# Two-layer cross attention: packed setup loads, a reordered setup, a strip-wise query-bias row, and another engine for the last two tiles' affine step

**Profile.** The page is one execution under the profiler, slowest core; times in us unless marked ns, Lnnn a source line. Parts: engine busy times, 40 slices in busy tenths (PEclk is TensorE's granted clock), DMA queues, the critical chain, the costliest instruction groups (busy, mean ns, idle before and its releaser), DMA issues.

```text
span 397.9 us, 8212 instructions
## 1 busy us (share of the span) xinstructions
PE 384.1 (97%) x2688; PEld 354.8 (89%) x2688; DVE 296.4 (74%) x648; ACT 311.9 (78%) x1367; POOL 288.6 (73%) x284
## 2 busy tenths in 40 slices
PE   8999999999999999999999999999999999999993
PEld 6686979999999989999999889999999889999983
DVE  6573778788687777876887687868887777787874
ACT  2465666999988748999898558998979569989982
POOL 8285169579965896689865896688955895789864
PEclk9999999999999999999999999999999999999998
DMA  6981981116460170228440170137440330322001
GB/s 208 398 283 69 337 276 74 63 67 142 111 217 34 30 283 15 65 65 202 135 153 15 53 263 14 68 108 172 129 156 2 89 119 20 122 77 79 27 15 41
DMA packets 29580, 47.71 MB, mean 120 GB/s; under 512 B 10465, under 2 KB 22626, under 8 KB 29538
## 3 DMA queue, kind: packets, MB, share of 16 engines
q1 hardware_dynamic: 28816, 46.45, 36.2%
q10 hardware_dynamic: 722, 0.74, 0.5%
HBM read 40.44 MB, written 6.74 MB: 119 GB/s over the span
## 4 chain that ended last, share of the span: by engine, by line
PE 75%; DVE 8%; ACT 7%; POOL 3%; DMA 3%; SPq 2%; issue 1%; POOLq 0%; DVEq 0%; ACTq 0%
PE bank L352 21%; PE bank L353 21%; PE bank L354 20%; PE bank L516 8%; DMA fs<-in_wv 3%; ACT attn L722 2%; PE bank L428 1%; ACT fs L753 1%; PE bank L462 1%; PE bank L380 1%; POOL xrow L1220 1%; POOL fs L1206 1%; PE bank L416 1%; SPq L307 1%; ACT kh_all L694 1%
## 5 line engine op out<-in xcount | busy, mean ns | idle before, releaser
L753 ACT ACTIVATE fs<-fs,negmax 128x77 f32<-128x77 f32 x496 | 172.4, 354 | 17.0 <-DVE negmax L990 12.5
L1206 POOL TENSOR_TENSOR fs<-fs,rsum 128x616 f32<-128x616 f32 x62 | 75.6, 1219 | 52.8 <-DVE rsum L1001 52.8
L753 ACT ACTIVATION_READ_ACCUMULATOR fs<-fs,negmax 128x1 f32 x496 | 95.7, 193 | 0.0
L1200 POOL TENSOR_TENSOR fs<-fs,rb 128x1232 f32<-128x1232 f32 x32 | 90.9, 2848 | 0.0
L352 PE MATMUL bank<-vo_hi,pt_hi 128*128 128x256 f32 x310 | 89.6, 289 | 0.0
L353 PE MATMUL bank<-vo_lo,pt_hi 128*128 128x256 f32 x310 | 86.7, 280 | 0.0
L354 PE MATMUL bank<-vo_hi,pt_lo 128*128 128x256 f32 x310 | 86.6, 280 | 0.0
L985 DVE SCALAR_TENSOR_TENSOR fs<-fs,bank 128x462 f32<-128x462 f32 (+1 forms) x96 | 55.4, 578 | 30.7 <-PE bank L354 28.5
L352 PE MATMUL bank<-g_hi,x1T_hi 128*128 128x462 f32 (+1 forms) x192 | 71.8, 374 | 0.0
L353 PE MATMUL bank<-g_lo,x1T_hi 128*128 128x462 f32 (+1 forms) x192 | 67.1, 349 | 0.0
L354 PE MATMUL bank<-g_hi,x1T_lo 128*128 128x462 f32 (+1 forms) x192 | 66.9, 348 | 0.0
(11 more groups left out here) (169 smaller groups left out, 761.5 us busy)
## 6 DMA issues: line engine op xcount, KB each, us to landing
fs<-in_fside SPq DMA_DIRECT2D x32, 616.0 KB, 4.0
xT_sb<-in_xT SPq DMA_DIRECT2D x4, 1024.0 KB, 6.7
out<-work SPq DMA_DIRECT2D x32, 128.0 KB, 1.8
rb<-rb_rows SPq DMA_DIRECT2D x4, 616.0 KB, 5.6
xrow<-in_x SPq DMA_DIRECT2D x4, 512.0 KB, 5.2
xrow<-in_x SPq DMA_DIRECT2D x4, 384.0 KB, 3.2
blk_v_hi<-vh_parts SPq DMA_DIRECT2D x8, 154.0 KB, 4.6
blk_v_lo<-vh_parts SPq DMA_DIRECT2D x8, 154.0 KB, 4.9
```

What stands on the lines that cost most here:

```text
L753: ins = nc.scalar.activation(e, e, ACT.Exp, bias=negmax[:, s % 2, h:h + 1], accum_out=sums[:, s % 2, h:h + 1])
L1200: g_.tensor_tensor(f_slot(s), f_slot(s), rb1[:, :], ALU.add).then_inc(f_biased, 1)
L1206: g_.tensor_tensor(p, p, rsum[:, s % 2, h0:h1].unsqueeze(2).broadcast_to([P, h1 - h0, KEYS]), ALU.mult).then_inc(probs_ready, 1)
```

**Timings so far.**

- median of three runs: 398.83 us
- profiled execution: 399.74 us, span 397.9 us
- TensorE busy (matmul, weight load): 97%, 89% of the span
- VectorE, ScalarE, GpSimd busy: 74%, 78%, 73%
- chain that ended last, by engine: PE 75%, DVE 8%, ACT 7%, POOL 3%, DMA 3%

**Reference program.**

```python
# layer 0 (one head, residual, gate)
q = x @ Wq.T + bq;  k = ctx @ Wk.T + bk;  v = ctx @ Wv.T + bv
out = softmax(q @ k.T) @ v
s = out @ (W1 + W2 + W3).T + b1 + b2 + b3
x1 = x + gamma * out * sigmoid(s)
# layer 1 (16 heads, bias added twice, residual, layer norm)
qh, kh, vh = heads(x1 @ wq + bq), heads(ctx @ wk + bk), heads(ctx @ wv + bv)
w = softmax(qh / 8 @ kh.T + 2 * fside)
y = merge(w @ vh) @ wo + bo + x1
result = (y - mean(y)) / sqrt(var(y) + 1e-6) * ln_g + ln_b
```

**Change tried.**

- The host stores the setup weights (and `x`, `wqT`, `wo`) so that each partition's part is contiguous; context and key weights of layer 0 come in one transfer, `Wq` and `Wv` in one, `W1` to `W3` in one. `gamma` becomes a column of `cols`; the bias rows go to 77 partitions; the layer-norm rows and the transposed `x` of the first batch are issued later.
- The fills `vT0` move behind `m` and `rb0`. The `vvs` fills are biased in PSUM by VectorE, rounded from PSUM by ScalarE, and subtracted from PSUM by VectorE, with no copy in SBUF.
- The bias row `rb1` puts four groups of heads in four strips of 32 output partitions; it comes after four `vh` fills, no longer two, and is stored by four transfers.
- The affine end of tiles 6 and 7 of the last batch is on VectorE; before, tile 6 had its normalisation on ScalarE and its affine end on GpSimd.

```diff
-SETUP = kT0 x2, vT0 x2, m x2, rb0, vvs x4, kh x8, vh x2, rb1, vh x6
+SETUP = kT0 x2, m x2, rb0, vT0 x2, vvs x4, kh x8, vh x4, rb1, vh x4
```

```diff
 # SyncE
-            sp.dma_start(cT_sb, cT.rearrange("(c p) n -> p c n", p=P)).then_inc(ld_ctx, 16)
-            sp.dma_start(wk0_sb, wk0T.rearrange("(c p) n -> p c n", p=P)).then_inc(ld_wk0, 16)
-            sp.dma_start(wv0_sb, wv0T.rearrange("(c p) n -> p c n", p=P)).then_inc(ld_wv0, 16)
-            sp.dma_start(wq0_sb, wq0.rearrange("(c p) n -> p c n", p=P)).then_inc(ld_wq0, 16)
-            for i, w in enumerate((w1T, w2T, w3T)):
-                sp.dma_start(w123[:, i, :].rearrange("p (c n) -> p c n", c=DC), w.rearrange("(c p) n -> p c n", p=P)).then_inc(ld_w123, 16)
+            sp.dma_start(rb1[:, 0:DC * AK + DC * D], ctx_wk0).then_inc(ld_ctx_wk0, 16)
+            sp.dma_start(work[:, DC * D:3 * DC * D], wqv0).then_inc(ld_wqv0, 16)
+            sp.dma_start(xrow[:, 0:3 * DC * D], w123).then_inc(ld_w123, 16)
             sp.dma_start(wk_sb, wk.rearrange("(c p) n -> p c n", p=P)).then_inc(ld_wk, 16)
             sp.dma_start(wv_sb, wv.rearrange("(c p) n -> p c n", p=P)).then_inc(ld_wv, 16)
-            load_xT(0)
-            sp.dma_start(wqT_sb[:, :, :], wqT.rearrange("(c p) n -> p c n", p=P)).then_inc(ld_w1, 16)
+            sp.dma_start(wqT_sb[:, :, :].rearrange("p c n -> p (c n)"), wqT).then_inc(ld_w1, 16)
+            sp.dma_start(ln_gb[:, :, :], rows[R_LNG:R_LNB + 1, :].partition_broadcast(P)).then_inc(ld_ln, 16)
             sp.wait_ge(w_lo_ready, 2)
...
+            sp.wait_ge(*evacuated(FILL_OF["vvs", NB - 1]))
+            load_xT(0)
             sp.wait_ge(wsum_ready, 2)
 # TensorE, rb1
-                        for pr in range(PAIRS):
-                            ins = mm(dst[0:HEADS, 0:AK], bq_blk[:, pr * HEADS:(pr + 1) * HEADS], kh_all[:, pr, :], start=pr == 0, stop=pr == PAIRS - 1)
+                        for i in range(STRIP_PAIRS):
+                            for g in range(STRIPS):
+                                pr = g * STRIP_PAIRS + i
+                                ins = mm(dst[g * STRIP:(g + 1) * STRIP, 0:AK], bq_blk[:, pr * STRIP:(pr + 1) * STRIP], kh_all[:, pr, :],
+                                         start=i == 0, stop=i == STRIP_PAIRS - 1)
 # ScalarE, vvs
-                        act.wait_ge(*evacuated(i))
-                        copy(vvs_hi[0:KEYS, n * BANK:(n + 1) * BANK], vvs_raw[n % 2]).then_inc(vvs_hi_ready, 1)
+                        act.wait_ge(vvs_biased, n + 1)
+                        act.wait_ge(vvs_chain, 2)
+                        copy(vvs_hi[0:KEYS, n * BANK + D:(n + 1) * BANK], ps[i % 8][0:KEYS, D:2 * D])
+                        nc.scalar.mul(vvs_hi[0:KEYS, n * BANK:n * BANK + D], ps[i % 8][0:KEYS, 0:D], small[0:KEYS, 0:1]).then_inc(vvs_hi_ready, 1)
 # VectorE, vvs_split and last_tile
-                v.tensor_tensor(vvs_lo[0:KEYS, n * BANK:(n + 1) * BANK], vvs_raw[n % 2],
-                                vvs_hi[0:KEYS, n * BANK:(n + 1) * BANK], ALU.subtract).then_inc(vvs_lo_ready, 1)
+                v.scalar_tensor_tensor(out=lo[:, 0:D], in0=src[0:KEYS, 0:D], scalar=small[0:KEYS, 0:1], in1=hi[:, 0:D],
+                                       op0=ALU.mult, op1=ALU.subtract)
+                v.tensor_tensor(lo[:, D:2 * D], src[0:KEYS, D:2 * D], hi[:, D:2 * D], ALU.subtract).then_inc(su_dve, 1)
...
-                end_norm()
+                end_affine(0, 6)
+                end_sum()
+                end_affine(1, 7)
 # GpSimd, last_tile
-                rstd_of(b, s - 1)
                 ln_affine(b, s - 2)
-                ln_affine(b, s - 1)
-                end_rstd()
+                end_rstd(s - 1)
+                end_rstd(s)
```

More of the change, by code:

```diff
@@ L39 @@
 PW = 2 * KEYS
+STRIP = 32
+STRIPS = P // STRIP
+STRIP_PAIRS = PAIRS // STRIPS
+STRIP_HEADS = HEADS // STRIPS
 AK = NB * KEYS
@@ L67, with build @@
 assert SCALE == 0.125 and CH == PT_FILLS[-1][1]
-C_BK0, C_BV0, C_BQ0, C_BQ1, C_BK1, C_BV1 = 0, 2, 4, 6, 14, 22
-NCOLS = 30
+C_BK0, C_BV0, C_BQ0, C_BQ1, C_BK1, C_BV1, C_GAMMA = 0, 2, 4, 6, 14, 22, 30
+NCOLS = 31
 R_B1, R_B2, R_B3, R_LNG, R_LNB = range(5)
-def build(nc, x, xT, cT, fside, wq0, wk0T, wv0T, w1T, w2T, w3T, wqT, wk, wv, wo, cols, rows, bo, gamma, ident_in, out, rb_dram, v_dram):
-    x_v = x.rearrange("(b t p) d -> p b t d", b=NB, t=TILES)
+def build(nc, x, xT, ctx_wk0, wqv0, w123, fside, wqT, wk, wv, wo, cols, rows, bo, ident_in, out, rb_dram, v_dram):
+    x_v = x.rearrange("p (b t d) -> p b t d", b=NB, t=TILES)
     xT_v = xT.rearrange("(c p) n -> p c n", p=P)
@@ L92, in build @@
         kh_all = sb("kh_all", [P, PAIRS, AK])
-        bq_blk = sb("bq_blk", [P, PAIRS * HEADS])
+        bq_blk = sb("bq_blk", [P, PAIRS * STRIP])
         m_all = sb("m_all", [P, DC, (NB - 1) * KEYS + P])
@@ L144, in build @@
         wv_sb = fs_slots[:, DC:2 * DC, 0:HEADS * DK]
-        w123 = xrow[:, 0:3 * DC * D].rearrange("p (w n) -> p w n", w=3)
+        w123_sb = xrow[:, 0:3 * DC * D].rearrange("p (w n) -> p w n", w=3)
         wsum = attn[:, 0:DC * D]
@@ L150, in build @@
         cT_hi, cT_lo = (t[:, :, :].rearrange("p i n -> p (i n)")[:, 0:DC * AK].rearrange("p (c n) -> p c n", c=DC) for t in (aT_hi, aT_lo))
[L151 to L154, removed]
+        wk0_sb = rb1[:, DC * AK:DC * AK + DC * D].rearrange("p (c n) -> p c n", c=DC)
+        wq0_sb = work[:, DC * D:2 * DC * D].rearrange("p (c n) -> p c n", c=DC)
+        wv0_sb = work[:, 2 * DC * D:3 * DC * D].rearrange("p (c n) -> p c n", c=DC)
         kT0 = [xrow[:, 3 * DC * D:3 * DC * D + AK], attn[:, DC * D + P:DC * D + P + AK]]
-        vT0 = [blk_k[:, 3 * D:3 * D + AK], rb1[:, DC * AK + DC * P:DC * AK + DC * P + AK]]
+        vT0 = [blk_k[:, c * AK:(c + 1) * AK] for c in range(DC)]
         wo_raw = fs_slots[:, 0:DC, 0:HEADS * DK]
@@ L159, in build @@
                      for j in range(PAIRS)] for x1T, pt in ((x1T_hi, pt_hi), (x1T_lo, pt_lo))]
-        rb_all = work[0:HEADS, 2 * DC * D:2 * DC * D + AK]
+        rb_all = work[:, 2 * DC * D:2 * DC * D + AK]
         end_hi, end_lo = (t[:, 0:CH * P // D, :].rearrange("p i (k n) -> p (i k) n", n=P) for t in (x1T_hi, x1T_lo))
         cT_sb = rb1[:, 0:DC * AK].rearrange("p (c n) -> p c n", c=DC)
-        bias_rows = blk_k[:, 0:3 * D].rearrange("p (r d) -> p r d", r=3)
-        bq0_rep = rb1[:, DC * AK:DC * AK + DC * P].rearrange("p (c n) -> p c n", c=DC)
+        bias_rows = xT_sb[0:KEYS, 0, 0:3 * D].rearrange("p (r d) -> p r d", r=3)
+        bq0_rep = work[:, 0:DC * P].rearrange("p (c n) -> p c n", c=DC)
         ps = [ctx.enter_context(nc.psum_tensor(f"bank{i}", [P, BANK], F32)) for i in range(8)]
@@ L175, in build @@
         X1T_IN_S0 = max(i for i in range(TILES) if i % NX == 2)
-        ld_ctx, ld_wk0, ld_wv0, ld_wq0, ld_wk, ld_wv = (sem(f"ld_{n}") for n in ("ctx", "wk0", "wv0", "wq0", "wk", "wv"))
+        ld_ctx_wk0, ld_wqv0, ld_wk, ld_wv = (sem(f"ld_{n}") for n in ("ctx_wk0", "wqv0", "wk", "wv"))
         ld_w123, ld_cols, ld_ident, ld_vec, ld_w1 = (sem(f"ld_{n}") for n in ("w123", "cols", "ident", "vec", "w1"))
+        ld_bo, ld_ln, vvs_biased = (sem(n) for n in ("ld_bo", "ld_ln", "vvs_biased"))
         f_loaded = [sem(f"f_loaded{i}") for i in range(SLOTS)]
@@ L189, in build @@
         cT_hi_ready, cT_lo_ready, w_hi_ready, w_lo_ready = (sem(n) for n in ("cT_hi_ready", "cT_lo_ready", "w_hi_ready", "w_lo_ready"))
-        vvs_hi_ready, vvs_lo_ready, pads_set, bq_ready, warm_ready = (sem(n) for n in ("vvs_hi_ready", "vvs_lo_ready", "pads_set", "bq_ready", "warm_ready"))
+        vvs_hi_ready, pads_set, bq_ready, warm_ready = (sem(n) for n in ("vvs_hi_ready", "pads_set", "bq_ready", "warm_ready"))
         vvs_chain, pool_chain, rb_stored, rb_loaded = (sem(n) for n in ("vvs_chain", "pool_chain", "rb_stored", "rb_loaded"))
@@ L216, in f_slot @@
             return fs[:, (s % SLOTS) * HKP + a:(s % SLOTS) * HKP + b]
-        SETUP = ([("kT0", i, "act") for i in range(DC)] + [("vT0", i, "dve") for i in range(DC)]
-                 + [("m", i, "act") for i in range(DC)] + [("rb0", 0, "dve")] + [("vvs", b, "dve") for b in range(NB)]
+        SETUP = ([("kT0", i, "act") for i in range(DC)] + [("m", i, "act") for i in range(DC)] + [("rb0", 0, "dve")]
+                 + [("vT0", i, "dve") for i in range(DC)] + [("vvs", b, "dve") for b in range(NB)]
                  + [("kh", j, "act") for j in range(PAIRS)]
-                 + [("vh", j, "dve") for j in range(2)] + [("rb1", 0, "dve")] + [("vh", j, "dve") for j in range(2, PAIRS)])
+                 + [("vh", j, "dve") for j in range(4)] + [("rb1", 0, "dve")] + [("vh", j, "dve") for j in range(4, PAIRS)])
         N_SETUP = len(SETUP)
@@ L300, in batch @@
                         load_x(b + 1, 0)
-            sp.dma_start(cT_sb, cT.rearrange("(c p) n -> p c n", p=P)).then_inc(ld_ctx, 16)
-            sp.dma_start(wk0_sb, wk0T.rearrange("(c p) n -> p c n", p=P)).then_inc(ld_wk0, 16)
-            sp.dma_start(wv0_sb, wv0T.rearrange("(c p) n -> p c n", p=P)).then_inc(ld_wv0, 16)
```

(108 more changed lines are left out.)

**Outcome.** Change in run time: -0.46%.

The changed kernel takes 398.25 us (median of 20 runs, 397.24 to 398.73) where the kernel before, run beside it, takes 399.83 us (median of 20, 398.25 to 401.52): a ratio of 0.9954, 95% interval 0.9942 to 0.9966. That is 0.5% faster. The prediction had asked for 2%.

A forecast was written before the change was run, and what follows sets the result against it. TensorE was taken to bound the steady state, unchanged; the gain lies in setup and tail. Loads 4.5 us, strips 3.2 and the covered 0.95 us wait, together 8.6, less 1 given back, plus tail 0.8: 398.8 to 390.4 us, range 387.5 to 394.0.

The forecast's parts named there:

- The step that failed: Setup, bias row on TensorE: starts once the keys are evacuated, with four value projections ahead covering its 0.95 us wait.
- the 0.95 us: Setup: TensorE's wait for the key evacuation ahead of the query-bias row, forecast to be covered by four value projections.
- The loads: Setup: weights sent in few large issues, about 4.2 MB at 408 GB/s ending near 13 us; 4.5 us saved.
- covered wait: Setup: the 0.95 us TensorE waits before the bias row, forecast to vanish behind four value projections.
- The strips: Setup, query-bias row on TensorE: four overlapping column strips need 1.1 us in place of 4.31; 3.2 us saved.
- The transfers: After the setup: first side-input transfers come closer to the stores of the value projections; 1 us given back.
- a late transposed input: Setup: keys' transposed input queues with inputs behind it, energy matmul waits past 40.35 us by some 2.5; about 401 us.
- The tail: Kernel's end: next-to-last tile's affine moved from GpSimd to VectorE, reciprocal root starts right after the variance; 0.8 us saved.

**Why the prediction was wrong.**

The prediction was 390.4 us (387.5 to 394.0) from 398.8 us; the changed kernel measured 398.25 us against 399.83 us. The direction was right and the size, 8.4 us, was five times too large. Most of the difference is one step that the prediction missed; with that step undone the change saves 5.9 us, and the rest lies in terms that were mis-sized.

- **The main cause.** The change moved the query fold, two VectorE copies of 64x8 elements that the bias row's matmuls need, from the head of the setup to behind four value evacuations, where one of them also runs beside a GpSimd subtraction and is held by it. TensorE was ready for the bias row at 28.39 us and waited 4.30 us for them. With only the move undone, so that the fold is early again, the kernel took 393.95 us, a ratio of 0.986 to the kernel before in place of 0.995, and the energy matmul started at 33.12 us in place of 39.94 us.
- **The step that failed.** The prediction let the bias row start as soon as the keys were evacuated: "with four value projections ahead of it the 0.95 us is covered too". In its place the runs showed a wait of 4.30 us. The prediction took the bias row's wait from the trace of before, where the key evacuation came last, and did not ask what else the row waits for. Its matmuls wait for two things, the evacuated keys and the folded query bias. In the trace of before the fold was done at 9 us, so that its wait didn't show; the change moves it, and the description of the change doesn't say so.
- **What the wait is made of.** The fold began at 30.10 us, behind the value evacuations; it then took 2.50 us. The second copy took 0.17 us; the first took 2.31 us and ended with a GpSimd subtraction (32.41 and 32.38 us). With the same values written by a reduction at the same place the fold took 0.33 us, the wait 1.95 us and the kernel 394.41 us. So of the wait, 2.35 us are the hold and 1.95 us the place. In the kernel's time ending the hold alone gave 3.8 us, the clock behind the wait included; the early place gave 0.5 us more, which lies within the noise of these runs, as the earliest start is in part given back to transfers (below). The Trainium skill, page "SBUF — State Buffer", section "Who interferes with whom", says that a VectorE copy in a two-port mode and a GpSimd instruction exclude each other for the whole instruction, while a reduction never contends; this case's trace agrees, 2.31 us for the held copy and 0.33 us for both reductions. In which mode the copy ran, no run shows.
- **The clock behind the wait.** TensorE did nothing for 4.30 us, and the granted clock was then 0.50, the 1.2 GHz level, from 33 to 36 us. With 18 needless matmuls in the wait it stayed at 1.00, bias row and value fills took 4.69 us in place of 7.24, and the kernel took 396.40 us in place of 398.25 us. The prediction had no such term. The Trainium skill, page "TensorE: Matmul & The Clock Gate", Part 1, tells that an idle TensorE falls to half its clock; the trace agrees with 0.50.
- **The loads** came as early as forecast, but their term was too large where it counts. The key weights were cast at 12.25 us, before at 16.68 us, 4.43 us gained (4.5 forecast). TensorE's first key projection gained only 2.41 us (17.85 us, before 20.26 us), because TensorE was busy until then with the fills ahead of it, 9.59 of the 10.27 us from 7.58 us on. When it was ready for the bias row, it stood 4.2 us ahead (worked out below), where the prediction had counted 4.5 us for the loads and 0.95 us for the covered wait, 5.45 us.
- **The strips** (four groups of heads side by side in the bias row) were right: with the fold early the bias row took 1.25 us, and 4.32 us without strips (1.1 and 4.31 forecast). In the changed kernel they ran at the lower clock and took 2.28 us.
- **The transfers** were rightly seen as giving something back once the setup is short, but were sized too small: in the changed kernel the stores of the values held nothing up (the first gate ran 10.50 us behind the energy matmul, as before); with the fold early, the energy matmul gained 6.82 us and the span 5.0 us, so 1.8 us went to the stores of the values, where the prediction had put 1 us. The loss it named as the way to a slower kernel, a late transposed input, didn't come: with the fold early, TensorE went into the energy matmul at 33.12 us with no wait.
- **The tail** gave 0.54 us of the 0.8 forecast.
- **What is left with the fold early.** The kernel then took 393.95 us, 5.9 us less than before, still 2.5 us short of the 8.4 us forecast. The terms above give it: lead and covered wait 1.3 us short, strips 0.1, transfers 0.8, tail 0.3.

The account of the changed kernel up to the energy matmul: TensorE was ready for the bias row at 28.39 us with four value fills done, before it started at 30.89 us with two. Two fills are 1.72 us (0.86 each), so it stood 30.89 - 28.39 + 1.72 = 4.2 us ahead. The wait took 4.3 us. The strips at the lower clock gave 4.31 - 2.28 = 2.0 us, and the four fills behind them, the first two of them at the lower clock, took 4.96 us (34.98 to 39.94) in place of 4 x 0.86 = 3.4: 1.5 us lost. 4.2 - 4.3 + 2.0 - 1.5 = 0.4 us, which is the 0.41 us measured.

**What to carry to other kernels.**

When a change makes a step start earlier, list every wait in front of it in the new order of each engine, not only the one that the old trace shows as last: an input that was ready early is invisible there, and a moved instruction can make it the last. A small VectorE copy beside a long GpSimd operation can last until that operation ends, as here 2.31 us in place of 0.17; give it a place where nobody waits for it, or a form that isn't held. And a wait of a few microseconds on TensorE can cost half as much again in the clock behind it: here 2.55 us behind a wait of 4.30 us.

**What the runs showed of the hardware that was not expected.**

- A VectorE copy of 64x8 elements, whose twin took 0.17 us, took 2.31 us beside a GpSimd subtraction of 4.51 us, and ended within 0.03 us of it; a reduction over the same elements was not held. At the head of the setup, before the change, the copy took 3.53 us and ended at 8.96 us, with the last of GpSimd's memsets there (8.94 us).
- The two additions of bias rows on VectorE (256 columns, both inputs in SBUF) took 0.41 and 0.42 us before, with GpSimd idle, and 2.52 and 2.46 us in the changed kernel, beside GpSimd's subtraction of the key weights (13.37 to 18.2 us). No run changed this alone. They delayed the gate evacuations, off the path here: TensorE had key projections to do.
- Four column strips of float32 matmuls overlapped well at the upper clock: 16 matmul records in 1.25 us, against 4.32 us for 16 records without strips, a factor of 3.5.
- TensorE's granted clock fell behind an idle time of 1.95 us, too (0.83 over 28 to 33 us, 0.72 over 33 to 36, with the reduction); before the change, with 0.95 us idle ahead of the bias row, it was 1.00 in both stretches.
